# First weight cut to 8 bits and turned in pairs, its low rank added after the turn

## What was changed

For the first weight, VectorE now multiplies a unit by the reciprocal of its scale, bounds it from below at -1 and writes it as int8, in one pass. Units that transfers turn go as pairs of bytes, in int16, to a landing place in `Spj` (`landed`), and a second VectorE pass (`unit_end`) bounds them from above, takes the bytes apart, adds the low rank that TensorE has put in PSUM in the turned layout (`pair`), and writes `Sfc`. The weight's columns are laid out for that on the host. Units 0, 1, 2, 3, 5 and from 7 on every fourth are rounded through int16 and bounded in two passes, turned by TensorE into the same PSUM bank that the low rank is added to, and copied out once, the first four by VectorE and the others by ScalarE. The second weight's cut goes through int16 in the same way, and is turned as before. Groups for the scales are one unit (the first 8) or two in place of four; odd squares of the first tile go to VectorE; all four tiles of x are loaded ahead of the weight, and `SUMS`, `CHUNKS`, `STATS` and the chunks' steps (`FC_STEP`) are set anew.

```diff
-BY_PE = [n for n in range(NFU) if n % 4 == 3]
-EVAC = {n: k + 1 for k, n in enumerate(BY_PE)}
+BY_PE = [0, 1, 2, 3, 5] + [n for n in range(7, NFU, 4)]
+OWN_EVAC = BY_PE[:4]
+EVAC = {n: k + 1 for k, n in enumerate(BY_PE[4:])}
+ADDED = {n: k + 1 for k, n in enumerate(
+    OWN_EVAC + [n for n in range(NFU) if n not in BY_PE])}
 TURN_AT = [16 * len([m for m in range(n % 3, n + 1, 3) if m not in BY_PE])
            for n in range(NUNIT)]
-SUMS = [[u for u in range(8, NUNIT)
-         if u - (8 if u < 49 else 7 if u < 57 else 6) == n] for n in range(NUNIT)]
-CHUNKS = [[] for n in range(NUNIT)]
+
+GROUPS = [(n, n + 1) for n in range(8)] + [(n, n + 2) for n in range(8, NFU, 2)]
+GROUP_OF = [g for g, (lo, hi) in enumerate(GROUPS) for n in range(lo, hi)]
+NGRP = len(GROUPS)
+
+PAIR_AT = [[n] if n < 4 else [n - 1] if n > 4 else [] for n in range(NFU + 1)]
+FC_STEP = [hc + 1 if hc < 4 else hc + 3 for hc in range(HCN)]
+FC_AT = [[hc for hc in range(HCN) if FC_STEP[hc] == n]
+         for n in range(NUNIT + 2)]
+SUMS = [[] for n in range(NUNIT)]
+for u in range(1, NUNIT):
+    SUMS[u - 1 if u < 8 else u - 2 if u < 10 else u - 3 if u < 13 else
+         u - 4 if u < 15 else u - 5 if u < 18 else
+         u - 6 if u < 49 else u - 5 if u < 57 else u - 4].append(u)
+CHUNKS = [[] for n in range(NUNIT + 2)]
 for c in range(24):
-    CHUNKS[37 + 11 * c // 16 if c < 16 else 17 + 2 * c if c < 20 else 36 + c
+    CHUNKS[36 + 14 * c // 16 if c < 16 else 19 + 2 * c if c < 20 else 38 + c
...
+def by_act(n):
+
+    return n < 2 * HCN and n % 2 == 0
+
+
+def act_squares(n):
+
+    return min(n, 2 * HCN - 1) // 2 + 1
+
+
+def dve_squares(n):
+
+    return (n + 1) // 2 if n < 2 * HCN else n + 1 - HCN
...
+        landed = [s_pj[:, 2 * D * (15 - k) + D:2 * D * (15 - k) + 2 * D]
+                  for k in range(3)]
...
-                    sync.dma_start_transpose(
-                        sfc3[:, :, m * 128:m * 128 + 128], tern[m % 3][:]
-                    ).then_inc(d_tr[m % 3], 16)
+                    src = low8[m % 3].bitcast(I16)
+                    if m - 3 in ADDED:
+                        sync.wait_ge(v_add, ADDED[m - 3])
+                    dst = landed[m % 3].bitcast(I16).rearrange(
+                        "p (c h) -> p c h", h=128)
                 else:
+                    src = tern8[m % 3][:].bitcast(BF16)
                     q, k = divmod(m - NFU, 4)
-                    sync.dma_start_transpose(
-                        spj_pair[:, 4 * k:4 * k + 4, q * 128:q * 128 + 128],
-                        tern8[m % 3][:].bitcast(BF16)
-                    ).then_inc(d_tr[m % 3], 16)
+                    dst = spj_pair[:, 4 * k:4 * k + 4, q * 128:q * 128 + 128]
+                sync.dma_start_transpose(dst, src).then_inc(d_tr[m % 3], 16)
...
             load(xs[0], 0, d_xs[0])
+            load(xs[1], 1, d_xs[1])
+            sync.dma_start(x0[0], t_x[256:384, :]).then_inc(d_x0[0], 16)
+            sync.dma_start(x0[1], t_x[384:512, :]).then_inc(d_x0[1], 16)
             wload(0)
-            load(xs[1], 1, d_xs[1])
-            wload(1)
-            wload(2)
-            sync.dma_start(x0[0], t_x[256:384, :]).then_inc(d_x0[0], 16)
-            wload(3)
             sync.dma_start(us[:], t_u[:, :]).then_inc(d_us, 16)
-            sync.dma_start(x0[1], t_x[384:512, :]).then_inc(d_x0[1], 16)
-            for n in range(4, 7):
+            for n in range(1, 7):
                 wload(n)
-            sync.dma_start(identf[:], t_id[:, :]).then_inc(d_idf, 16)
             sync.wait_ge(v_xn, 1)
             wload(7)
             sync.wait_ge(v_xn, 2)
             wload(8)
+            sync.dma_start(identf[:], t_id[:, :]).then_inc(d_idf, 16)
             for m in range(NUNIT):
-                sync.wait_ge(v_ab, m + 1)
+                sync.wait_ge(v_cut, m + 1)
...
-                gp.wait_ge(a_abs, GRP * g + GRP)
-                c = slice(GRP * g, GRP * g + GRP)
-                if g < NFU // GRP:
-                    settled(gp.tensor_scalar(thr[:, c], wsum[:, c], 0.5 / D,
-                                             0.5e-5, ALU.mult, ALU.max))
-                    gp.tensor_tensor(hsc2[:, c], thr[:, c], thr[:, c],
-                                     ALU.mult)
-                    gp.tensor_scalar(nthr[:, c], thr[:, c], -1.0, None,
-                                     ALU.mult).then_inc(g_thr, 1)
-                    settled(gp.tensor_tensor(rthr[:, c], thr[:, c],
-                                             cvec[:, 5:6].broadcast_to(
-                                                 (128, GRP)), ALU.pow))
-                    if g > 1:
-                        gp.wait_ge(p_ut, g - 1)
-                    gp.tensor_tensor(
-                        usd[:, (g % 2) * GRP * R:(g % 2 + 1) * GRP * R
-                            ].rearrange("p (c r) -> p c r", r=R),
-                        us3[:, c, :],
-                        rthr[:, c].unsqueeze(2).broadcast_to((128, GRP, R)),
-                        ALU.mult).then_inc(g_us, 1)
-                else:
-                    q = NFU + g - NFU // GRP
-                    lo = GRP * g
-                    settled(gp.tensor_tensor(wsum[:, lo:lo + 2],
-                                             wsum[:, lo:lo + 2],
-                                             wsum[:, lo + 2:lo + 4], ALU.add))
-                    settled(gp.tensor_tensor(thr[:, q:q + 1],
-                                             wsum[:, lo:lo + 1],
-                                             wsum[:, lo + 1:lo + 2], ALU.add))
-                    settled(gp.tensor_scalar(thr[:, q:q + 1], thr[:, q:q + 1],
-                                             0.5 / HF, 0.5e-5, ALU.mult,
-                                             ALU.max))
-                    gp.tensor_scalar(nthr[:, q:q + 1], thr[:, q:q + 1], -1.0,
-                                     None, ALU.mult).then_inc(g_thr, 1)
+                lo, hi = GROUPS[g]
+                c = slice(lo, hi)
+                gp.wait_ge(a_abs, hi)
+                settled(gp.tensor_scalar(scl[:, c], wsum[:, c], 1.0 / D,
+                                         1e-5, ALU.mult, ALU.max))
+                gp.tensor_tensor(rscl[:, c], scl[:, c],
+                                 cvec[:, 5:6].broadcast_to((128, hi - lo)),
+                                 ALU.pow).then_inc(g_thr, 1)
+                gp.wait_ge(g_thr, g + 1)
+                if lo >= 8:
+                    gp.wait_ge(p_ut, GROUP_OF[hi - 9] + 1)
+                at = lo % 8 * R
+                gp.tensor_tensor(
+                    usd[:, at:at + (hi - lo) * R].rearrange(
+                        "p (c r) -> p c r", r=R),
+                    us3[:, c, :],
+                    rscl[:, c].unsqueeze(2).broadcast_to((128, hi - lo, R)),
+                    ALU.mult).then_inc(g_us, 1)
+                gp.tensor_tensor(hsc2[:, c], scl[:, c], scl[:, c],
+                                 ALU.mult).then_inc(g_hsc, 1)
...
-            def low_rank(n):
-
-                g, k = divmod(n, GRP)
-                c = ((g % 2) * GRP + k) * 128
-                te.wait_ge(a_ut, g + 1)
+            def pair(n):
+
+                te.wait_ge(a_ut, GROUP_OF[n] + 1)
                 if n > 1:
-                    te.wait_ge(v_lr, n - 1)
-                for half in range(2):
-                    te.matmul((xh, pjb)[n % 2][half], uTs[0:16, c:c + 128],
-                              gfold[0:16, half * 512:half * 512 + 512],
-                              start=True, stop=True).then_inc(p_lr, 1)
+                    unit_in(n - 2)
+                elif n == 1:
+                    te.wait_ge(v_xt, 2)
+                else:
+                    te.wait_ge(a_g, 1)
+                turned = n in BY_PE
+                if turned:
+                    te.wait_ge(v_cut, n + 1)
+                t = tern[BY_PE.index(n) % 3] if turned else None
+                at = n % 8 * 128
+                for blk in range(DCN):
+                    cols = slice(blk * 128, blk * 128 + 128)
+                    if turned:
+                        te.matmul((xp, pjp)[n % 2][:, cols], t[:, cols],
+                                  identb[:], start=True, stop=False)
+                    mm = te.matmul((xp, pjp)[n % 2][:, cols],
+                                   gfold[0:16, cols],
+                                   uTs[0:16, at:at + 128],
+                                   start=not turned, stop=True)
+                mm.then_inc(p_pair, 1)
...
-            def unit(n):
-
-                te.wait_ge(v_ab, n + 1)
-                te.wait_ge(a_ut, min(n // GRP + 2 if n > 1 else 1,
-                                     NFU // GRP))
-                if EVAC[n] > 1:
-                    te.wait_ge(a_ev, EVAC[n] - 1)
-                for blk in range(DCN):
-                    cols = slice(blk * 128, blk * 128 + 128)
-                    mm = te.transpose(pt[:, cols], tern[n % 3][:, cols],
-                                      identb[:])
```

(239 more changed lines are left out.)

116 lines of the change are left out of this document (48 added, 68 removed).

## What the kernel has to compute

```
def bitlinear(x, w):
    scale = clip(mean(abs(w), axis=1, keepdims=True), 1e-5, None)
    tern = clip(round(w / scale), -1.0, 1.0)
    return x @ (tern * scale).T

def ffn(x, fast_b, w_fc, w_proj, u, v, gate):        # rank 16, hidden 4096, dim 1024
    h = bitlinear(x, w_fc) + gate * (x @ v.T @ fast_b.T @ u.T)
    r = maximum(h, 0.0)
    return bitlinear(r * r, w_proj)

x = x + layernorm(attn(layernorm(x)))                # x: [2, 16384, 1024] float32
x = x + layernorm(ffn(layernorm(x)))
```

## Where the time went without the edit

| | before |
|---|---|
| time, median of 3 runs | 1063.69 us (1063.3 to 1064.06) |
| the profiled execution, time and span | 1066.89 us, 1065.3 us |
| TensorE busy | 1005.2 us (94%) |
| VectorE busy | 565.0 us (53%) |
| ScalarE busy | 362.1 us (34%) |
| GpSimd busy | 50.4 us (5%) |
| first pass of the cut, first weight (L1452), mean | 1278 ns |

### One profiled run, no edit

How to read it: one execution, slowest core, us unless ns; L and a number is a source line. 1 busy time by engine, 2 the same in 40 slices (tenths; PEclk the granted TensorE clock), 3 DMA queues, 4 the chain that set the end, 5 groups by cost and what they waited for, 6 DMA issues and landing times.

```text
span 1065.3 us, 14990 instructions; the slowest of 8 cores (1054.7 to 1065.3 us)
## 1 busy us (share of the span) xinstructions
PE 1005.2 (94%) x4933; PEld 455.8 (43%) x4933; DVE 565.0 (53%) x813; ACT 362.1 (34%) x697; POOL 50.4 (5%) x105
## 2 busy tenths in 40 slices
PE   3588879999999999999999999999999999999997
PEld 1222334444444444544544444444444444444443
DVE  3667987754654654453455444634455353544333
ACT  4667888541002531143212341124311242013200
POOL 1211121100001000000000000000000000000000
PEclk9988999999999999999999999999999999999999
DMA  8799998961564125610445123622236301411021
GB/s 270 170 226 230 213 246 217 209 134 59 134 164 143 61 50 115 160 52 8 76 108 132 47 46 70 167 54 71 47 82 168 80 21 30 119 50 40 1 71 49
DMA packets 106367, 116.93 MB, mean 110 GB/s; under 512 B 82333, under 2 KB 82589, under 8 KB 106292
## 3 DMA queue, kind: packets, MB, share of 16 engines
q1 hardware_dynamic: 102324, 103.64, 37.8%
q0 software_dynamic: 3728, 12.25, 6.0%
q10 hardware_dynamic: 240, 0.07, 0.0%
HBM read 87.79 MB, written 17.31 MB: 99 GB/s over the span
## 4 chain that ended last, share of the span: by engine, by line
PE 87%; DMA 4%; DVE 3%; issue 2%; POOL 1%; SPq 1%; ACT 1%; DVEq 0%; ACTq 0%; POOLq 0%
PE pjp L652 39%; PE fcb L635 34%; PE pjp L635 3%; DMA stg<-wfc 2%; PE xp L804 1%; PE xp L652 1%; PE xp L767 1%; PE fcb L652 1%; DMA r<-x 1%; PE pt L635 1%; DVE below L1452 1%; DMA Sfc<-tern 1%; PE pjp L701 1%; SPq L350 1%; DVE tern L1464 1%
## 5 line engine op out<-in xcount | busy, mean ns | idle before, releaser
L635 PE MATMUL fcb<-xnT,Sfc 128*128 128x512 bf16 x1792 | 407.2, 385 | 1.8 <-DMA Sfc<-tern 0.9
L652 PE MATMUL pjp<-Spj,r 128*128 128x512 fp8e4 x1664 | 365.1, 379 | 0.0
L635 PEld LDWEIGHTS fcb<-xnT,Sfc 128*128 128x128 bf16 x1792 | 172.3, 99 | 219.8 <-issue 27.2
L1434 DVE TENSOR_TENSOR r<-fcb,rpp 128x512 bf16<-128x512 f32 x192 | 132.1, 690 | 216.4 <-ACT rpp L1035 215.2
L652 PEld LDWEIGHTS pjp<-Spj,r 128*128 128x128 bf16 x1664 | 160.4, 98 | 192.7 <-issue 2.8
L1035 ACT ACTIVATE rpp<-fcb,hsc 128x512 f32<-128x512 f32 x192 | 131.2, 686 | 219.2 <-PE fcb L635 216.4
L998 ACT ACTIVATE lv<-mv,cvecs 128x1 f32<-128x1 f32 x64 | 18.7, 293 | 277.7 <-DVE mv L1379 200.5
L1369 DVE TENSOR_TENSOR xy<-pjp,oscb 128x512 f32<-128x512 f32 x60 | 41.3, 688 | 126.3 <-PE pjp L652 126.3
L652 PE MATMUL pjp<-Spj,r2b 128*128 128x512 fp8e4 x256 | 55.4, 379 | 0.0
L1374 DVE BATCH_NORM_STATS2 s<-xy 128x6 f32<-128x512 f32 x64 | 44.4, 694 | 8.7 <-DVE xy L1369 5.3
L635 PE MATMUL pjp<-xnT,Sfc 128*128 128x512 bf16 x176 | 41.8, 389 | 6.4 <-ACT rpp L1035 4.1
(11 more groups left out here) (181 smaller groups left out, 708.4 us busy)
## 6 DMA issues: line engine op xcount, KB each, us to landing
xy<-x SPq DMA_DIRECT2D x31, 512.0 KB, 4.8
out<-xy SPq DMA_DIRECT2D x31, 512.0 KB, 2.9
xs<-x SPq DMA_DIRECT2D x25, 512.0 KB, 5.2
xy<-wfc SPq DMA_DIRECT2D x16, 512.0 KB, 5.2
xy<-wpj SPq DMA_DIRECT2D x16, 512.0 KB, 5.5
stg<-wfc SPq DMA_DIRECT2D x10, 512.0 KB, 6.9
stg<-wpj SPq DMA_DIRECT2D x8, 512.0 KB, 4.6
xs<-wpj SPq DMA_DIRECT2D x8, 512.0 KB, 4.9
```

The source lines that it names most:

```text
L635: mm = te.matmul(bank, s_fc[:, dci * HF + hc * 128:dci * HF + hc * 128 + 128], xnT[:, dci * TT:(dci + 1) * TT], start=(dci == 0), stop=(dc ...
L652: mm = te.matmul(dst, squares(j)[:, hc * TT + s * 128: hc * TT + s * 128 + 128], spj_even[:, hc // 2, hc % 2, half * 512:half * 512 + 512] ...
L1434: ve.tensor_tensor(squares(j)[:, hc * TT:(hc + 1) * TT], bank, rpp[n % 2][:], ALU.mult).then_inc(v_r2, 1)
```

## Forecast, written ahead of the run

The prediction took TensorE to bound the kernel except in the first 200 us. VectorE's sum fell from 147 to 123 us, overlapping with about 23 us off the DMA engines; it took 22 us, giving 1042 us, range 1031 to 1056.

## Timing with the edit

New time over old: 1.0209, so slower.

The changed kernel takes 1087.12 us (median of 4 runs, 1085.11 to 1088.25); the kernel before took 1063.88 us beside it. The ratio is 1.0209, with a 95% interval of 1.0192 to 1.0226: 23 us slower. The profiled execution has a span of 1085.1 us, with TensorE busy for 1037.3 us of it, 32 us more than before, and VectorE for 531.6 us, 33 us less.

What follows compares the result with a forecast made beforehand.

Steps and rivals of the forecast that it cites:

- TensorE still has 72 pieces of 1.73 us ... and its small turns on top.: First part: TensorE's 56 chunks and 16 early parts take 125 us beside the preparation, so gains overlap; 22 us taken.
- the stretch in which the prediction saw VectorE and the transfers full: In the first weight's loop: VectorE at 19.14 of 20 us, DMA share 1.02 at only 221 GB/s.
- Groups are of one or two, and the slot is free after one pass.: First weight's loop: the cut waits only for its unit's own sum; VectorE's sum falls from 147 to 123 us.
- The first chunk some 10 us sooner: Start of the layer: the first chunk, at 41.06 us before, should begin some 10 us sooner.
- VectorE and the DMA engines relieved: Weight preparation: VectorE's sum falls by 24 us, and half the bytes take about 23 us off the DMA engines.
- The rival by which the time would end slower, dear passes on VectorE: First weight: add and 8-bit cast 3 us dearer together, VectorE at 4 us a unit, about 1075 us; slower had chance 0.07.
- whatever the first part saves comes off the end: After the first 200 us the rest is unchanged, so the first part's saving, taken as 22 us, shortens the whole.

## Review

### Why the prediction was wrong

The forecast was 1042 us, 22 us faster, and the kernel became 23 us slower.

**The main cause: TensorE's matmuls with 128-row and 16-row weights by turns.** In twelve of the 32 units of the first weight, which TensorE turns itself, the change puts a 16-row low-rank matmul behind each 128-row turn. Each matmul then starts 160 ns after the one ahead of it, where 16-row matmuls in a row start 69 ns apart, all at full clock. A unit takes 2.56 us, not 1.1, and behind it TensorE's clock was mostly found at half: the next chunk took 3.1 us, not 1.83, in the unit looked at. Issuing the eight turns first and then the eight low ranks, with nothing else changed, made the kernel 24.3 us faster (1083.2 to 1058.9 us, all turning transfers replaced by plain ones in both; in this form the kernel before takes 1059.2). That is as much as the whole loss of 24.0 us in this form, but it isn't the same time. By the median of the eight cores, the changed kernel is 12 us behind when its fifth chunk begins, 19 us when the first tile's chunks end (158.0 against 139.0 us), and 24 us at the end. The edit makes the first tile end 23.9 us sooner, at 134.1 us, which is more than it had lost, and the 5 us that are lost behind the first tile stay lost. A kernel that kept going from one to the other but added to the block of one step earlier kept the 160 ns, so it is the switch between the two kinds and not the adding at once to the same place. That it is the number of rows, and not the change from one tensor to another, wasn't tried apart. The Trainium skill has a rule that may bear on this in its page "TensorEngine Tiling (Array Packing)", section "Tiling Modes": "Changing tiling mode (not just tile) drains the TensorE". It has no time for it there; that a 16-row weight counts as such a mode is a reading of the page, and the trace fits it with some 90 ns for each switch (160 less 69).

**What the clock adds.** Twelve times 2.56 less 1.1 us is 17.5 us, and 24.3 were gained. With plain transfers, from 66 to 150 us, TensorE was busy for 82.2 of 84 us with a granted clock of 0.87, and with turns and low ranks apart the clock was 0.98. So a stretch can count as busy in the profile and still be one in which the clock falls to the lower level. The kernel before had a clock as low in that stretch (0.88, and 0.86 with plain transfers), but TensorE was idle there for 8 to 11 of the 84 us and could bear it. What the clock costs by itself shows in the kernel that only has the first row sums ahead, which keeps the 160 ns: in its profiled execution three of the cores had a clock of 0.99 to 1.00 there and ended the first tile at 141 to 142 us, and five had 0.88 to 0.90 and ended it at 148 to 152 us, some 8 us later. The kernel with the low rank one block late points the same way: it has the same spacing and a clock of 0.93, and is 10.8 us faster than the changed one. What decides between the two clocks isn't shown by any run.

**"TensorE still has 72 pieces of 1.73 us ... and its small turns on top."** This is the step that failed. The prediction counted TensorE's large matmuls, 125 us, and left the small ones without a price, though they were what the change altered on the engine that bounds the kernel. The kernel before turned eight units at about 0.98 us with their low rank (0.46 and 0.52), 8 us in all; the changed one turns twelve at 2.56 us, 31 us in all, even before what the half clock costs. And there was little room for it: before the change TensorE was already busy for 17.14 of the 20 us from 120 to 140 us, the stretch in which the prediction saw VectorE and the transfers full. In the changed kernel four chunks of the first tile take 13.57 us on a TensorE that never waits (74.15 to 87.72 us), of which four chunks at full rate are 7.3 us; the turned unit, three low ranks, u's turns and half clock are the rest.

**"Groups are of one or two, and the slot is free after one pass."** By this the prediction took the loop for untied. The loop was indeed untied for the cut, but ScalarE's order tied a new one at the start. Each of the first row sums was put behind the copy of u of the unit before, and that behind TensorE. ScalarE waited 38.3 us for the turns of u (5.6 us before), and the DMA engines were at a share of 0.29 between 40 and 60 us, as the next loads waited for the cuts. Putting the row sums of the first units ahead gave 7.7 us (1083.2 to 1075.6 us, with plain transfers). The prediction had read that the row sums no longer needed groups of four, and not how far ahead of the cut they now stood: one unit, where eight had been summed before the loop.

**The first chunk some 10 us sooner: right, and worth nothing.** It began at 32.4 us, not 41.0, but the fourth chunk after it began at 68.0 us, not 54.9.

**VectorE and the DMA engines relieved: right.** The adding pass took 1.21 us against 1.28 assumed, the cast to 8 bits 0.75 as assumed, and VectorE's busy time in the first 190 us fell from 139 to 104 us. The rival by which the time would end slower, dear passes on VectorE, didn't happen. Neither engine was the bound any more, so none of this came off the end.

**Where the gain would have gone.** The prediction held that whatever the first part saves comes off the end. With turns and low ranks apart, the first tile's chunks end sooner than in the kernel before: at 134.1 against 139.0 us by the median of the cores, at 134.0 against 144.5 us on the slowest ones (both with plain transfers). But the first early part of the second layer begins only 1.7 us sooner by the median, and the end is the same, 1054.9 us in both. So the second weight's part gives back what was won, 5 us by the median and 8 to 9 us on the slowest cores. In the first 250 us VectorE waits 45.4 us for ScalarE's results of the second tile's chunks, and 19.3 us in the kernel before. In VectorE's order, what follows those chunks at each step is now the cut of the step's own unit; before, it was the cut of the unit two steps on, so a look-ahead of two units is gone. That this order is the reason is read from the traces; it wasn't tried. With the row sums ahead as well, the kernel comes to 1050.8 us, so the change does hold a gain of about 8 us (1059.2 for the kernel before in the same form), some third of the 22 that were forecast; with turning transfers it wasn't measured.

### What to carry to other kernels

Price every small matmul that a change adds or reorders on the engine that bounds the stage, with its neighbours: a matmul with few rows costs what it should beside its like, and more than twice that when it takes turns with full ones (160 against 69 ns here). Issue them in runs, as here all eight turns of a unit and then its eight low ranks. The kernel tried here set the start flag on the first matmul of each PSUM bank alone; since it leaves the turning transfers out, no run shows that its sums come out right. When a change shortens the work of one loop, look for each engine at how far ahead of its consumer it stands in program order; a look-ahead that shrank from eight units to one cost 7.7 us here.

### What the runs showed of the hardware that was not expected

- Matmuls of 128 columns at full clock that go between 128-row and 16-row weights (and between two sets of tensors) start 160 ns apart; in runs of eight of the same kind, each with its own weight load, some 69 ns apart. At half clock the two-sized sequence takes 215 ns each.
- Adding to PSUM columns that the matmul just ahead has written costs nothing that could be seen beside adding one block later: 160 ns in both.
- TensorE's clock was granted at 0.83 over 84 us in which the profile has the engine busy for 83.2 us. It fell again and again behind the sixteen matmuls that alternate, the next chunk taking 3.1 us in place of 1.83. With the row sums ahead and the same spacing it stayed at 0.99 to 1.00 on three cores of eight, over the same 84 us. The Trainium skill's page "TensorE: Matmul & The Clock Gate", section "Part 1: The HAM clock gate (the "warmup" mystery)", ties the lower clock to an idle array. Here it fell while the profile has the engine busy, so the busy share alone doesn't tell when that is.
- On VectorE, 128x1024 from float32 to int8 or int16 with a scale takes 0.75 us, from int16 to bf16 with two bounds 0.43 us, from int16 to fp8 0.69 us, and the pass that reads every second byte, adds a PSUM operand and writes bf16 1.21 us.
